# The loops of the relation aggregation written out, with VectorE's bucket numbers read one group ahead

## The chip, the cores and the metric

The kernel runs on one core of a Trainium2 chip, as a single launch that executes two graph layers one after the other. What is measured is the device time in microseconds from the start to the end of that launch. The kernel is written by hand for the five engines: TensorE (PE), VectorE (DVE), ScalarE (ACT), GpSimd (POOL) and SyncE (SP). Each engine has its own instruction stream, and the streams meet in semaphores.

## The reference, cut to what matters

The change lies in one stage of the second layer: the sum over edges by relation, and, on the same engines in the same loop, the linear-attention block that runs beside it.

```python
# relation aggregation (L1_gnn): 53,125 edges, 6 relations, 3,125 nodes, 256 features
transformed = einsum('ni,rio->rno', xn, W) + b[:, None, :]
msgs = transformed[edge_types, src]
agg = zeros((6, 3125, 256)).at[edge_types, dst].add(msgs)     # -> sT in the kernel

# mixing block (L1_mix), per node tile of 125 rows
q = elu(xn @ Wq) + 1;  msg = (q KV) / (q . ksum) @ Wm;  msg = layernorm(msg)
h = relu(concat([xn, msg]) @ W1) @ W2
x = x + ... + xn + layernorm(h)
```

Everything ahead of this stage (the sorting of the edges, the first layer, the product `transformed`) and behind it (attention over the six relations, the experts) stays as it is.

## The kernel before, in words

The stage is `aggregate_and_mix` (L1668 to L1901). An earlier stage sorts the edges into 150 buckets, one for each pair of a node tile (25 of them) and a relation (6), and lays them out as 576 tiles of 128 edges. The table `tab` holds the edge's source row and its place in the bucket, and the row `tb` holds, for each tile, the number of the bucket it belongs to. A bucket ends in a partly filled tile, and the tiles past the last bucket hold no edges at all; their source row is 0.

Two tiles form a group (G = 2), twelve groups form a round (GR = 12), so there are 24 rounds. For each tile:

- POOL gathers 128 rows of `transformed` into one of four group buffers (L1706). It waits until TensorE has used the buffer four groups ago (`used`).
- DVE makes a one-hot matrix of 128 x 125 from the tile's places (`one_hot`, L1759). It does so two groups ahead.
- PE multiplies the gathered rows with the one-hot matrix into PSUM (`sums`, L1847), in two buffers of one group each. It waits for the gather, for the one-hot and for the buffer (`added`).
- DVE adds the product onto the bucket's columns of `sT` (`add_group`, L1768). Which columns these are is only known from the table, so DVE first reads two bucket numbers from `tb` into registers.

Between the groups stands one step of the mixing block for the next node tile (`mix(r + 1, g)`): its steps for g = 0, 1, 2, 4, 5, 6, 8, 10 and 11 pass the work around PE, DVE and ACT. After group 5 DVE finishes a layer norm (L1808), PE transposes its result (L1874, group 6), ACT copies it, and PE runs the large product `hid` (L1881, group 8).

The order of each engine is fixed by hand: DVE does `add_group(g)` and then `mix(r + 1, g)`; PE does `sums(r, g)` and then `mix(r + 1, g)`. On PE, ACT and SP the 24 rounds are one hardware loop (`Fori`, L1898, L1749, L1723); on DVE 23 rounds are a loop (L1834) and the last is written behind it. POOL's stream is written out already.

In a loop the round number is a register. So the value that a wait asks for, the column of `tab` that a one-hot uses, the address of `tb` and the addresses of `lift` and `drop` (L1792) are worked out by small register instructions of the engine's sequencer. The read of the numbers is the helper `tile_numbers` (L475, its load is recorded at L478):

```python
return nc.values_load_multi_w_load_instructions(
    tb[0:1, bass.ds(first, count)], engines=(kind,), min_val=0, max_val=None, ...)[1]
```

Two other stages read such numbers: `aggregate_and_rank` (L552), written out, four numbers at the start of each group, and a stage around L1219 to L1225, written out, four numbers one group ahead. Two stages read one number at a time inside a loop (L2457 on DVE, L2440 on PE).

Of the kernel before, what the change touches and what calls it, by code (L numbers as in the profile page):

```python
# [474 lines left out]
def tile_numbers(nc, eng, tb, first, count):  # L475

    kind = {"vector": mybir.EngineType.DVE, "tensor": mybir.EngineType.PE}[eng]
    return nc.values_load_multi_w_load_instructions(  # L478
        tb[0:1, bass.ds(first, count)], engines=(kind,), min_val=0, max_val=None,
        skip_runtime_bounds_check_because="a bucket is a count of starts below the tile")[1]  # L480
# [1187 lines left out]
def aggregate_and_mix(nc, ph, cn, so, source, acc, w, kept, x_d, xT_d, out_d):  # L1668

    G, NG, GR = 2, 4, 12  # L1670
    tiles, tab = so.tiles, so.tab
    rounds = tiles // (G * GR)
# [26 lines left out]
    with nc.Block() as block:  # L1699
# [9 lines left out]
        @block.sync  # L1709
        def _(sp):  # L1710
            def fetch(t):
                sp.wait_ge(h_made, t + 1)
                sp.dma_start(xTt[:, :, :], xT_d[:, bass.ds(t, 1), :, :].rearrange("p a k f -> p (a k) f")).then_inc(xT_in, 16)
                sp.wait_ge(based, t + 1)
                sp.dma_start(xt[:, :], one(rows(x_d)[:, bass.ds(t, 1), :])).then_inc(x_in, 16)

            def store(t):
                sp.wait_ge(y_ready, t + 2)
                sp.dma_start(one(rows(out_d)[:, bass.ds(t, 1), :]), y[:, :]).then_inc(stored, 16)
            sp.sem_inc(h_made, 1)  # L1720
            sp.sem_inc(based, 1)
            fetch(0)
            with sp.Fori(0, rounds) as r:  # L1723
                fetch(r + 1)
                store(r)
            store(rounds)
            sp.wait_ge(stored, 16 * NT + 16)

        @block.scalar
        def _(act):  # L1730
            def mix(t, g):
                if g == 0:
                    act.wait_ge(lowered, t + 1)
                    nc.scalar.activation(low[:, :, :], low[:, :, :], ACT.Exp).then_inc(exped, 1)
                if g == 4 or g == 10:
                    i = g // 10
                    act.wait_ge(var_ready, t * 2 + i + 1)
                    nc.scalar.activation(sd[:, i, :], ve[:, i, :], ACT.Sqrt).then_inc(rooted, 1)
                if g == 6:
                    act.wait_ge(turned, t + 1)  # L1740
                    nc.scalar.activation(mT[:, :, :], pt[:, :, :], ACT.Copy).then_inc(mT_ready, 1)
                if g == 8:
                    act.wait_ge(h_made, t + 2)
                    for m in range(4):
                        ins = nc.scalar.activation(hr[:, m, :], hid[:, m, :], ACT.Relu, bias=w["hb"][:, m:m + 1])
                    ins.then_inc(relued, 1)
            for g in range(GR):
                mix(0, g)
            with act.Fori(0, rounds) as r:  # L1749
                for g in range(GR):  # L1750
                    mix(r + 1, g)

        @block.vector
        def _(dve):
            def one_hot(r, g, j):
                if j == 0:
                    dve.wait_ge(used[g % NG], r * (GR // NG) + (g // NG + 1))
                t = bass.ds(r * (GR * G) + g * G + j, 1)
                ins = nc.vector.tensor_scalar(hot[:, g % NG, j, :], cn["ramp"][:, 0:P], tabf[:, t, 1], 1.0, ALU.is_equal, ALU.mult)  # L1759
                if j == G - 1:  # L1760
                    ins.then_inc(hot_ready[g % NG], 1)

            def add_group(r, g, last):
                numbers = tile_numbers(nc, "vector", so.tb, r * (GR * G) + g * G, G)
                dve.wait_ge(used[g % NG], r * (GR // NG) + (g // NG + 2))
                for j in range(G):
                    a = one(acc[:, bass.ds(numbers[j], 1), :])
                    nc.vector.tensor_tensor(a, a, prod[g % 2][:, j, :], ALU.add).then_inc(summed, 1)  # L1768
                    if g + 2 < GR:
                        one_hot(r, g + 2, j)  # L1770
                    elif not last:
                        one_hot(r + 1, g + 2 - GR, j)
                    dve.wait_ge(summed, r * (GR * G) + (g * G + j + 1))
                dve.sem_inc(added[g % 2], 1)  # L1774

            def stats(t, i, src, chain):
                chain(nc.vector.bn_stats(st[:, i, :], src))
                dve.sem_inc(gate_v, 1)
                chain(nc.vector.bn_aggr(mv[:, i, :], st[:, i, :]))
                nc.vector.tensor_scalar(ve[:, i, :], mv[:, i, 1:2], EPS, None, ALU.add).then_inc(var_ready, 1)  # L1780

            def mix(t, g):

                if g == 0:
                    dve.wait_ge(q_made, t + 1)
                    nc.vector.tensor_scalar(low[:, :, :], pq[:, :, :], 0.0, None, ALU.min).then_inc(lowered, 1)
                if g == 1:
                    dve.wait_ge(exped, t + 1)
                    nc.vector.scalar_tensor_tensor(q1[:, :, :], pq[:, :, :], 0.0, low[:, :, :], ALU.max, ALU.add).then_inc(q_ready, 1)
                    dve.wait_ge(x_in, t * 16 + 16)  # L1790
                    dve.wait_ge(y_ready, t + 1)
                    nc.vector.tensor_scalar(base[:, :], xt[:, :], lift[:, bass.ds(t, 1)], drop[:, bass.ds(t, 1)],  # L1792
                                            ALU.mult, ALU.add).then_inc(based, 1)
                if g == 2:
                    chain = Chain(dve, steps, t * CH)
                    dve.wait_ge(d_made, t + 1)
                    dve.wait_ge(q_ready, t + 2)
                    chain(nc.vector.tensor_scalar(rr[:, :, :], pd[:, :, :], 1e-6, None, ALU.add))
                    chain(nc.vector.reciprocal(rr[:, :, :], rr[:, :, :]))
                    nc.vector.tensor_tensor(rr[:, :, :], q1[:, :, :], rr[:, :, :], ALU.mult).then_inc(qn_ready, 1)  # L1800
                if g == 4:
                    dve.wait_ge(o_made, t + 1)
                    stats(t, 0, po[:, 0:D], Chain(dve, steps, t * CH + 2))
                if g == 5:
                    chain = Chain(dve, steps, t * CH + 4)
                    dve.wait_ge(rooted, t * 2 + 1)
                    chain(nc.vector.reciprocal(rs[:, 0, :], sd[:, 0, :]))
                    nc.vector.tensor_scalar(ma[:, :], po[:, 0:D], mv[:, 0, 0:1], rs[:, 0, :], ALU.subtract, ALU.mult).then_inc(ma_ready, 1)  # L1808
                if g == 10:
                    dve.wait_ge(y_made, t + 1)  # L1810
                    stats(t, 1, py[:, 0:D], Chain(dve, steps, t * CH + 5))
                if g == 11:
                    chain = Chain(dve, steps, t * CH + 7)
                    dve.wait_ge(rooted, t * 2 + 2)
                    dve.wait_ge(stored, t * 16 + 16)
                    chain(nc.vector.reciprocal(rs[:, 1, :], sd[:, 1, :]))
                    chain(nc.vector.tensor_scalar(y[:, :], py[:, 0:D], mv[:, 1, 0:1], rs[:, 1, :], ALU.subtract, ALU.mult))
                    chain(nc.vector.tensor_tensor(y[:, :], y[:, :], w["g2"][:, :], ALU.mult))
                    chain(nc.vector.tensor_tensor(y[:, :], y[:, :], base[:, :], ALU.add))
                    nc.vector.tensor_tensor(y[:, :], y[:, :], w["b2"][:, :], ALU.add).then_inc(y_ready, 1)  # L1820
            for s in range(2):
                dve.sem_inc(added[s], 1)
            dve.sem_inc(stored, 16)
            for g in range(2):
                for j in range(G):
                    one_hot(0, g, j)
            for g in range(GR):
                mix(0, g)

            def one_round(r, last):  # L1830
                for g in range(GR):
                    add_group(r, g, last)
                    mix(r + 1, g)
            with dve.Fori(0, rounds - 1) as r:  # L1834
                one_round(r, False)
            one_round(rounds - 1, True)

        @block.tensor
        def _(pe):
# [55 lines left out]
            pe.sem_inc(y_ready, 1)  # L1895
            for g in range(GR):
                mix(0, g)
            with pe.Fori(0, rounds) as r:  # L1898
                for g in range(GR):
                    sums(r, g)  # L1900
                    mix(r + 1, g)  # L1901
# [808 lines left out]
```

## Time and profile before

| | us |
|---|---|
| median of 3 runs | 4787.1 (4783.79 to 4789.54) |
| the profiled execution, device time | 4790.5 |
| its span, first to last instruction | 4788.8 |
| the stage of the change, first one-hot to last store chain | 2518 to 3466 |
| mean granted TensorE clock | 0.80 of full speed |

Over the whole span PE is busy 3315.9 us (69%), DVE 2511.3 us (52%), POOL 2152.3 us (45%) and ACT 920.5 us (19%). The kernel is a chain of stages with barriers between them, so a stage's share of the time is read from its own stretch, and the busy shares of the whole say little about it.

### The profile page before, as it was taken

How to read it: one execution, taken by the hardware profiler on the slowest of the kernel's cores; microseconds unless marked ns; L12 is line 12 of the kernel's file. 1: busy time of each engine (PE TensorE's matmuls, PEld its weight loads, DVE VectorE, ACT ScalarE, POOL GpSimd, SP SyncE). 2: the span in 40 equal slices, each digit the busy share in tenths (PEclk: the TensorE clock that was granted, in tenths of full speed). 3: DMA queues.
4: the chain of work that ended last, by engine and by line, in shares of the span. 5: the costliest groups of instructions: out<-in, count | busy, mean ns of one | idle time of the engine just before them, and what ended most of it. 6: DMA issues, size and time to landing. Idle time of an engine off the chain costs nothing. (4 is left out here: it accounts for less than half of the span.)

```text
span 4788.8 us, 70744 instructions
## 1 busy us (share of the span) xinstructions
PE 3315.9 (69%) x17840; PEld 2584.3 (54%) x17841; DVE 2511.3 (52%) x7717; ACT 920.5 (19%) x2171; POOL 2152.3 (45%) x2212
## 2 busy tenths in 40 slices
PE   1755627666438997672976777776699999457695
PEld 0543314444338886441445666666567777457684
DVE  4457938888618887566345656665523333222001
ACT  0300000000014552210111111111033333034342
POOL 2756757777567772454725666665400000000102
PEclk7977759888659998555987777777699999678897
DMA  1100013333402222002332333338700000230112
GB/s 54 24 6 4 2 45 100 101 106 105 96 3 37 43 42 54 21 2 107 106 102 84 93 94 95 95 93 84 75 8 5 5 5 5 88 123 5 44 32 70
DMA packets 198691, 271.22 MB, mean 57 GB/s; under 512 B 75437, under 2 KB 159517, under 8 KB 197107
## 3 DMA queue, kind: packets, MB, share of 16 engines
q0 software_dynamic: 91392, 145.04, 15.2%
q1 hardware_dynamic: 107111, 124.13, 8.2%
q8 instruction: 62, 1.02, 0.1%
q14 instruction: 126, 1.03, 0.1%
HBM read 203.13 MB, written 65.82 MB: 56 GB/s over the span
## 5 line engine op out<-in xcount | busy, mean ns | idle before, releaser
L1706 POOL DMA_INDIRECT r_gath<-transformed,tab_c x576 | 549.5, 954 | 392.9 <-PE r_prod L1847 252.7
L224 POOL DMA_INDIRECT table_wc<-wc_rec,wc_addr x416 | 410.1, 986 | 375.9 <-issue 124.3
L1847 PE MATMUL r_prod<-r_hot,r_gath 128*128 128x125 f32 x2304 | 416.4, 345 | 193.2 <-DVE r_hot L1759 142.7
L224 POOL DMA_INDIRECT table_ka<-ka_rec,ka_addr x416 | 405.8, 975 | 245.8 <-issue 125.2
L531 POOL DMA_INDIRECT ag_gath<-support,ka_tab x448 | 426.5, 952 | 178.1 <-issue 135.7
L1847 PEld LDWEIGHTS r_prod<-r_hot,r_gath 128*128 128x128 f32 x2304 | 382.2, 253 | 226.9 <-DVEq L1774 122.4
L2420 POOL DMA_INDIRECT by_expert<-f_nodes,f_pos x25 | 29.6, 1183 | 957.5 <-DVE f_pos L2395 950.2
L1768 DVE TENSOR_TENSOR r_sT<-r_sT,r_prod 128x250 f32 x576 | 239.5, 416 | 355.3 <-issue 168.8
L683 PE MATMUL ag_prod<-ag_gath,ag_hot 128*125 128x256 f32 x896 | 283.7, 472 | 188.8 <-DMA ag_gath<-support,ka_tab 185.5
L1234 DVE SCALAR_TENSOR_TENSOR bm_acc<-bm_pen,b_ge,bm_acc 128x125 bf16 x1152 | 325.3, 345 | 44.0 <-DVE bm_acc L1234 15.1
L683 PEld LDWEIGHTS ag_prod<-ag_gath,ag_hot 128*125 128x125 f32 x896 | 196.3, 229 | 265.8 <-DMA ag_gath<-support,ka_tab 226.5
L1185 POOL DMA_INDIRECT b_ge<-gat_rows,kb_tab x288 | 282.9, 982 | 91.7 <-issue 87.5
L1971 PE MATMUL r_pqk<-r_sc_T,r_w 128*128 128x375 f32 x800 | 264.8, 489 | 17.7 <-ACT r_sc_T L2040 17.6
L556 DVE TENSOR_TENSOR x<-x,ag_prod 125x256 f32 x448 | 188.3, 420 | 100.5 <-PE ag_prod L683 67.8
L1110 PE MATMUL bm_hid<-xT,bu_w 128*128 128x125 f32 x1600 | 197.7, 278 | 52.4 <-PEq L64 52.4
L1110 PEld LDWEIGHTS bm_hid<-xT,bu_w 128*128 128x128 f32 x1600 | 197.6, 195 | 57.9 <-issue 52.5
L156 ACT ACT_TABLE_LOAD x4 | 5.1, 1283 | 1136.5 <-PEq L64 1136.5
L1120 PE MATMUL bm_y<-bu_w,bm_hT 128*125 128x256 f32 x800 | 195.5, 388 | 34.5 <-DVE bm_ys L1139 34.2
L2252 PE MATMUL f_hid<-f_rT,f_w 128*128 128x128 f32 (+1 forms) x1824 | 218.0, 278 | 1.9 <-ACT f_rT L2278 1.9
L2252 PEld LDWEIGHTS f_hid<-f_rT,f_w 128*128 128x128 f32 x1824 | 213.4, 194 | 4.4 <-ACT f_rT L2278 2.8
L1971 PEld LDWEIGHTS r_pqk<-r_sc_T,r_w 128*128 128x128 f32 x800 | 152.3, 193 | 116.2 <-ACT r_sc_T L2040 17.8
L546 DVE TENSOR_SCALAR ag_hot<-ramp,ka_tab 128x125 f32<-128x125 f32 x448 | 163.3, 366 | 36.8 <-PEq L64 36.8
(547 smaller groups left out, 6328.4 us busy)
## 6 DMA issues: line engine op xcount, KB each, us to landing
transformed<-c_tr SPq DMA_DIRECT2D x75, 250.0 KB
expert_out<-bm_ys SPq DMA_DIRECT2D x100, 125.0 KB
r_gath<-transformed,tab_c POOLq DMA_INDIRECT x576, 2.8
f_wd<-in_L_ffn_Wd_dram SPq DMA_DIRECT2D x8, 1024.0 KB
ag_gath<-support,ka_tab POOLq DMA_INDIRECT x448
table_ka<-ka_rec,ka_addr POOLq DMA_INDIRECT x416
table_wc<-wc_rec,wc_addr POOLq DMA_INDIRECT x416, 3.3
e_y_head<-expert_out SPq DMA_DIRECT2D x1, 6500.0 KB
```

Source lines behind the costliest of these rows:

```text
L224: nc.gpsimd.indirect_dma_start(self.table, bass.IndirectOffsetOnAxis(ap=self.addr[:, c:c + 1], axis=0), self.rec[:, c, :], None).then_inc( ...
L531: nc.gpsimd.indirect_dma_start(gath[:, b, t % G, :], None, source, bass.IndirectOffsetOnAxis(ap=tab[:, t, 0:1], axis=0)).then_inc(gathered ...
L683: ins = nc.tensor.matmul(prod[k % 2][j // 2][0:P, j % 2, :], hot[:, g, j, :], gath[:, g, j, :], start=True, stop=True)
L1110: ins = self.nc.tensor.matmul(self.hid[n % 2][:, m, :], self.w1[:, e, k, m * 128:(m + 1) * 128], self.xT[:, k, t, :], start=(k == 0), stop ...
L1120: ins = self.nc.tensor.matmul(self.y[n % 2][:, 0:D], self.hT[:, n % 2, m, :], self.w2[:, n % N_EXP0, m, :], start=(m == 0), stop=(m == sel ...
L1185: nc.gpsimd.indirect_dma_start(ge[:, t, :], None, source, bass.IndirectOffsetOnAxis(ap=tab[:, t, 0:1], axis=0)).then_inc(gathered[g], 16)
L1234: nc.vector.scalar_tensor_tensor(a, pen[:, t % NP, :], ge[:, t, 16 + h:17 + h], a, ALU.subtract, ALU.min).then_inc(least, 1)
L1706: nc.gpsimd.indirect_dma_start(gath[:, b, t % G, :], None, source, bass.IndirectOffsetOnAxis(ap=tab[:, t, 0:1], axis=0)).then_inc(gathered ...
L1768: nc.vector.tensor_tensor(a, a, prod[g % 2][:, j, :], ALU.add).then_inc(summed, 1)
L1847: ins = nc.tensor.matmul(prod[g % 2][:, j, h * P:(h + 1) * P], gath[:, b, j, h * 128:(h + 1) * 128], hot[:, b, j, :], start=True, stop=True)
L1971: ins = nc.tensor.matmul(pqk[i % 2][:, :], w[:, k, c * 128:(c + 1) * 128], sc_T[:, s, k, 3 * P * hh:3 * P * (hh + 1)], start=(k == 0), sto ...
L2252: ins = nc.tensor.matmul(self.hid[s][m // 4][:, m % 4, :], self.w1[:, k, m * 128:(m + 1) * 128], self.rT[:, k, :], start=(k == 0), stop=(k ...
```

## The change

In the body of `aggregate_and_mix` the hardware loops of SP, ACT, DVE and PE become Python loops, so that all 24 rounds are written out as straight code. `add_group` takes the two bucket numbers from a list `ahead`, which was filled one group earlier, and reads the next group's two numbers before it waits for `used`. The first pair is read at the start of DVE's stream.

```diff
-            with sp.Fori(0, rounds) as r:
+            for r in range(0, rounds):
                 fetch(r + 1)
                 store(r)
...
-            with act.Fori(0, rounds) as r:
+            for r in range(0, rounds):
                 for g in range(GR):
                     mix(r + 1, g)
...
+            ahead = [tile_numbers(nc, "vector", so.tb, 0, G)]
+
             def add_group(r, g, last):
-                numbers = tile_numbers(nc, "vector", so.tb, r * (GR * G) + g * G, G)
+                numbers = ahead.pop()
+                k = r * GR + g + 1
+                if k < rounds * GR:
+                    ahead.append(tile_numbers(nc, "vector", so.tb, k * G, G))
                 dve.wait_ge(used[g % NG], r * (GR // NG) + (g // NG + 2))
                 for j in range(G):
                     a = one(acc[:, bass.ds(numbers[j], 1), :])
...
-            with dve.Fori(0, rounds - 1) as r:
+            for r in range(0, rounds - 1):
                 one_round(r, False)
             one_round(rounds - 1, True)
...
-            with pe.Fori(0, rounds) as r:
+            for r in range(0, rounds):
                 for g in range(GR):
                     sums(r, g)
                     mix(r + 1, g)
```

## Rows read from the trace of the kernel before

**Rows 1.** Groups by line in the stage, 2515 to 3465 us; busy, mean | idle before.

```profile
L1706 POOL DMA_INDIRECT r_gath<-transformed,tab_c x576 | 549.5, 954 | 392.9 <-PE r_prod L1847 252.7 <-issue 129.4 <-POOLq L64 10.8
L1768 DVE TENSOR_TENSOR r_sT<-r_sT,r_prod 128x250 f32 x576 | 239.5, 416 | 355.3 <-issue 168.8 <-PE r_prod L1847 148.7 <-DVE r_sT L1768 0.7
```

**Rows 2.** Timeline of all engines from 2900 us, one round: start, length, [idle <-releaser].

```profile
2900.04 1.22 PE L1874 MATMUL r_pt<-ident,r_ma 125*128 125x125 f32 x4 [2.38 <-DVE r_ma L1808]
...
2901.06 3.62 PE L1847 MATMUL r_prod<-r_hot,r_gath 128*128 128x125 f32 x16
...
2908.89 1.95 PE L1847 MATMUL r_prod<-r_hot,r_gath 128*128 128x125 f32 x16
...
2910.28 0.41 DVE L1768 TENSOR_TENSOR r_sT<-r_sT,r_prod 128x250 f32 x1 [3.17 <-PE r_prod L1847]
...
2912.53 0.41 DVE L1768 TENSOR_TENSOR r_sT<-r_sT,r_prod 128x250 f32 x1 [0.90 <-issue]
...
2920.22 0.41 DVE L1768 TENSOR_TENSOR r_sT<-r_sT,r_prod 128x250 f32 x1 [1.02 <-issue]
...
2922.60 0.42 DVE L1768 TENSOR_TENSOR r_sT<-r_sT,r_prod 128x250 f32 x1 [0.57 <-issue]
...
2932.30 0.42 DVE L1768 TENSOR_TENSOR r_sT<-r_sT,r_prod 128x250 f32 x1 [0.98 <-issue]
...
2937.59 1.22 PE L1874 MATMUL r_pt<-ident,r_ma 125*128 125x125 f32 x4 [2.38 <-DVE r_ma L1808]
```

**Rows 3.** Timeline of PE, the same transposes in two early rounds.

```profile
2600.82 1.22 PE L1874 MATMUL r_pt<-ident,r_ma 125*128 125x125 f32 x4 [2.38 <-DVE r_ma L1808]
2637.83 1.22 PE L1874 MATMUL r_pt<-ident,r_ma 125*128 125x125 f32 x4 [2.39 <-DVE r_ma L1808]
```

**Rows 4.** Busy time by stretch; the last three figures: PEclk, DMA share, GB/s.

```profile
3200.00:3240.00 40.00, 29.03 (x165) 26.84 (x166) 24.16 (x72) 5.28 (x11) 23.38 (x25) 0.76 0.33 94
3250.00:3290.00 40.00, 28.82 (x167) 25.75 (x165) 24.19 (x72) 4.90 (x10) 24.44 (x27) 0.79 0.82 83
3340.00:3380.00 40.00, 29.62 (x150) 26.30 (x150) 22.13 (x67) 4.90 (x10) 21.05 (x22) 0.67 0.87 84
```

**Rows 5.** Waits between 3290 and 3465 us: total, times, longest.

```profile
PE r_prod L1847 <- DMA r_gath<-transformed,tab_c: 50.1, 34, 2.7
```

**Rows 6.** Sequencer instructions of DVE by line, 2600 to 3240 us: ns min/median/max.

```profile
L478 DVEq TENSOR_LOAD <-tb_c x206: 523/528/542, 2600.3 to 3239.7; - x103
L478 DVEq FUSED_REGOPS  x189: 53/53/53, 2600.2 to 3239.7; - x189
L1765 DVEq ALU_OP  x34: 45/45/45, 2606.0 to 3232.3; - x34
L1834 DVEq COMPARE_BRANCH  x17: 56/56/56, 2619.1 to 3219.2; - x17
```

**Rows 7.** The loads of `tile_numbers` in the stages with four numbers and with one.

```profile
L478 DVEq TENSOR_LOAD <-ka_tb x112: 339/343/612, 713.3 to 1272.1; - x112
L478 DVEq TENSOR_LOAD <-f_tb x32: 303/305/326, 4463.8 to 4727.5; - x32
```

**Rows 8.** Timeline of DVE, the stage that reads its numbers a group ahead.

```profile
1504.97 0.87 DVE L1234 SCALAR_TENSOR_TENSOR bm_acc<-bm_pen,b_ge,bm_acc 128x125 bf16 x3 [0.45 <-ACT bm_pen L1194]
```

**Rows 9.** Queues that bring code, written-out stage, 700 to 1280 us: packets, MB, share.

```profile
q14 instruction: 33, 0.27, 0.1%
q8 instruction: 12, 0.20, 0.1%
```

**Rows 10.** The same for 2600 to 3240 us, inside the loops.

```profile
q14 instruction: 3, 0.02, 0.0%
```

**Rows 11.** Timeline of DVE inside a group of that written-out stage.

```profile
818.95 0.42 DVE L556 TENSOR_TENSOR x<-x,ag_prod 125x256 f32 x1 [0.43 <-issue]
```

**Rows 12.** Busy time by stretch inside one round; third figure from the end: PEclk.

```profile
2938.00:2943.50 5.50, 5.50 (x27) 5.50 (x27) 2.63 (x9) 0.38 (x1) 2.11 (x3) 0.50 0.17 48
2944.00:2948.00 4.00, 4.00 (x39) 4.00 (x38) 0.79 (x3) 1.13 (x4) 1.46 (x3) 1.00 0.35 91
```

## The prediction

> **What bounds the kernel now.** I read the groups by line first, for the stage alone. POOL's gathers, 576 of 0.95 us, leave it idle for 392.9 us of some 945, and DVE's adds wait 168.8 us for "issue" and 148.7 us for the product [rows 1]. So the largest idle time ahead of the adds is time in which DVE waits for nobody: its sequencer is at work. Then I followed one round in the timeline of all engines [rows 2]. From the transposes at 2900.04 to the same ones at 2937.59 it takes 37.55 us, and two parts make it up.
>
> The PE part runs from the transposes to the add of group 9 at 2910.28. It is 10.2 us: PE waits for nothing and works through the transposes, the sums of groups 7 and 8 (3.62 us), the large product `hid` and the sums of group 9, while DVE's add stands idle for 3.17 us and is released by PE. The DVE part runs from there to the next transposes, 27.3 us: the adds of groups 10, 11 and 0 to 5 come one after the other, each released by "issue", with the mixing steps between them, and PE in its turn waits for DVE (2.38 us ahead of the transposes). Only what shortens one of these two parts shortens a round; POOL, ACT and SP are on neither.
>
> The rounds aren't all alike. From 2600.82 to 2637.83 one took 37.0 us [rows 3], later ones 37.55. And near 3245 us the gathers change: DMA's share goes from 0.33 to 0.82 and 0.87 while the bytes per second fall from 94 to 83 [rows 4]; the tiles past the last bucket all read row 0. A round's bytes then take 37.55 x 94 / 84 = 42 us, 3.5 us a group, and PE's sums wait 50.1 us for gathers there [rows 5]. From the first add at 2546.6 us to 3245 there are (3245 - 2547) / 37.4 = 18.7 rounds; the other five rounds are paced by the gathers, and nothing that DVE gains is kept in them.
>
> **The change part by part.** I price a register instruction by two adds. Ahead of group 10's add there is a read with its address instruction, idle 0.90 us; ahead of group 4's there is besides the instruction of 45 ns that works out a wait's value, idle 0.98 [rows 2, 6]. So an instruction of about 50 ns costs some 0.09 us of DVE's path, a little more than its own length.
>
> What the written-out code removes from the DVE part, for each round:
> - the address instruction (53 ns) ahead of the read, 7 groups (group 0 has none of its own): 7 x 0.09 = 0.63 us;
> - the wait value of L1765 for group 4: 0.09 us;
> - the loop's end ahead of group 0: its idle time is 1.02 us, with the branch, against 0.57 ahead of group 1 [rows 2, 6], which itself will be 0.48 without its address instruction: 0.54 us;
> - wait values and addresses inside the mixing steps (L1785, L1797, L1806, L1814, L1790, L1792). Where the vector unit is still busy with the instruction before, part is hidden; I take three at 0.05, one at 0.09 and the pair around L1792 at 0.12: 0.36 us.
>
> Together 1.6 us. The register instructions ahead of the one-hots (24 for each round) are worth nothing: the one-hot starts behind an add of 0.41 us, which covers them; without that cover each would cost 0.09. Those of PE, ACT and SP lie beside a busy PE or a waiting engine: nothing, too.
>
> The read itself is the open price. It is the same number of reads, at the same place of DVE's stream: behind the last step of the group before, ahead of the wait for `used`. Being one group early helps only if the sequencer goes on while the load is under way. The nearest row speaks against it: the stage that reads a group ahead still has 0.45 us idle at a group's start [rows 8], its load of 0.34 us and a register instruction (the profile names ACT as the releaser there, so this isn't clean). I take the load as blocking, wherever it stands. Its length is 528 ns for two numbers at an address in a register; four numbers at a fixed address take 343, one number in a loop 305 [rows 6, 7]. The one number's address is in a register as well, so the form of the address isn't what makes 528; the second number is. I take 528 ns as unchanged, the row that it is nearest to, and keep 343 (a gain of 8 x 0.19 = 1.5 us a round) as the other end.
>
> The Trainium skill, page "Runtime: NRT & Kernel Launch", section "Instruction fetch mechanics", puts a register load at about 200 ns for each register. The step from one number to two, 305 to 528 ns, agrees with it; four numbers in 343 ns don't [rows 6, 7].
>
> Straight code has to be brought in. In the loops it was resident: 3 packets of code in 640 us [rows 10]. In the written-out stage DVE's kind of queue brought 33 packets for 448 tiles [rows 9], one for each 14 tiles, and inside a group of it an add stands 0.43 us late for "issue" where its neighbours have no idle time at all [rows 11]. A round has 24 tiles and the mixing steps, but less register work than now: I take 1.5 such stalls of 0.36 us, a fifth of them in the PE part: 0.4 us on the path. Bounds: 0 and 0.7.
>
> The same section of the Trainium skill's runtime page says that crossing a boundary of the instruction memory is mostly hidden. The row has 0.43 us in the open [rows 11], so the row decides. By the page the 0.4 us would be nothing and the forecast 7 us lower.
>
> Then the PE part. PE's clock is at 1.2 GHz from the transposes on (0.50 between 2938.0 and 2943.5) and at 2.4 GHz from 2944.0 (1.00) [rows 12]; sixteen matmuls take 3.62 us at the one level and 1.95 at the other [rows 2]. The part has 6.2 us at 1.2 GHz, so it would be 10.2 - 3.1 = 7.1 us wholly fast and 10.2 + 4.0 = 14.2 wholly slow. The same instructions took 37.0 us in an early round and 37.55 in the settled ones [rows 2, 3], so the length of the slow stretch depends on how the rounds fall. A shorter round has less idle PE time in it. I take the 0.5 us by which the early round was shorter.
>
> The sum for each round: 1.6 - 0.4 + 0.5 = 1.7 us, a round of 35.9. Of the 18.7 rounds ahead of 3245 us 18 hold a whole path and gain, and the piece that is left about 0.9 us: 18 x 1.7 + 0.9 = 31.5 us. The groups behind 3245 us gain nothing; what is late next there is the gather. The first read, ahead of the one-hots at the start, lies beside the first loads: nothing. Against the profiled execution 4790.5 - 31.5 = 4759.0; the median of the runs lies 3.4 us below that execution, so 4756.
>
> **The rivals.** (a) The read gets shorter or is hidden. For it: it is the change's second half, and the row of four numbers shows a read of 343 ns. Against: rows of one and two numbers, above. With 343 ns a round gains 1.7 + 1.5 = 3.2 us: 18 x 3.2 + 1.7 = 59, so 4728. Wholly hidden it would be 8 x 0.53 = 4.2 us on top of 1.7, near 4680; POOL's floor, 24 gathers at 0.95 us [rows 1] and about 0.3 of issue between them, some 30 us a round, would just allow it.
>
> (b) The change does what it says and nothing is left. The rise of PE's clock would have to come 2.4 us later behind the transposes than now, each of them costing half a microsecond: the PE part goes from 10.2 to 11.4 and eats the 1.2 us of DVE. For it: the early and the settled rounds show that such a shift happens by itself. Time 4787, give or take 9.
>
> (c) Slower. It is the same mechanism at its end: the whole PE part at 1.2 GHz, 14.2 us, which costs 4.0 - 1.2 = 2.8 us a round and 50 us in all: 4837. It decides from a rise 3.5 us later on. Against it: PE has more work in the same time when the round gets shorter, and nothing in the PE part itself changes. Code for PE comes as well (12 packets in the written-out stage [rows 9]), and a stall in the PE part would work the same way; PE's sequencer is ahead of its matmuls there, so I give it little.
>
> **How the numbers follow.** The forecast 0.65; (a) 0.17; (b) 0.11; (c) 0.07. A measurement of this kernel tells some 0.2%, 9.6 us, from no change. The forecast's own range is 4738 to 4774 (with stalls of code from 0 to 0.7 us, and the PE part's term from 0 to 1.0). The range of 80% takes in (a) at 343 ns and stops short of (b): 4718 to 4776. Faster 0.82, same 0.11, slower 0.07.
>
> **What would show it.** If right: the read still takes about 528 ns and the idle time ahead of the adds of groups 1, 2 and 3 is near 0.48 us in place of 0.57; group 0's as well in place of 1.02; about 1.5 times a round an add stands 0.3 to 0.4 us later; many packets of code in the stage; settled rounds near 35.9 us; and the last five rounds still near 42 us. Wrong, if a read near 343 ns shows, or an idle time near zero ahead of an add (then the sequencer goes on under a load), or if PE's clock rises more than a microsecond sooner or later behind the transposes than 6.2 us, or if POOL or a gather releases PE's sums ahead of 3180 us.

## The result and the profile after

| | before | after |
|---|---|---|
| median of 3 runs, us | 4787.1 | 4735.3 (4733.8 to 4738.8) |
| span of the profiled execution, us | 4788.8 | 4733.6 |

The ratio is 0.9894, with a 95% interval of 0.9871 to 0.9916: 51.8 us less. The forecast was 4756, with a saving of 31.5 us, which was too small by some 20. The time lies inside the 80% range (4718 to 4776) and below the range that the forecast gave itself (4738 to 4774).

The page of the changed kernel, with the groups that answer to [rows 1] (the add now stands at L1773, the sums at L1852, `hid` at L1886 and the transposes at L1879, five lines further down) and the queues that bring code:

```profile
PE 3273.4 (69%) x17840; PEld 2548.7 (54%) x17841; DVE 2516.4 (53%) x7717; ACT 919.4 (19%) x2171; POOL 2151.5 (45%) x2212
q8 instruction: 91, 1.49, 0.1%
q14 instruction: 160, 1.31, 0.1%
L1706 POOL DMA_INDIRECT r_gath<-transformed,tab_c x576 | 548.8, 953 | 344.7 <-PE r_prod L1852 192.2
L1773 DVE TENSOR_TENSOR r_sT<-r_sT,r_prod 128x250 f32 x576 | 239.5, 416 | 309.3 <-PE r_prod L1852 149.4
```

DVE's adds have lost 46 us of idle time (355.3 to 309.3), while the part that waits for the product looks the same (148.7 and 149.4). That is a sum over two stretches that behave differently. The adds from 2600 us to the transposes of round 18, before and after, and then the adds from there on, before and after:

```profile
L1768 DVE TENSOR_TENSOR r_sT<-r_sT,r_prod 128x250 f32 x408 | 169.7, 416 | 238.3 <-issue 132.6 <-PE r_prod L1847 78.4
L1773 DVE TENSOR_TENSOR r_sT<-r_sT,r_prod 128x250 f32 x405 | 168.4, 416 | 190.1 <-issue 100.6 <-PE r_prod L1852 68.7
...
L1768 DVE TENSOR_TENSOR r_sT<-r_sT,r_prod 128x250 f32 x132 | 54.8, 415 | 99.5 <-PE r_prod L1847 67.0 <-issue 24.0 <-DVE r_sT L1768 0.7
L1773 DVE TENSOR_TENSOR r_sT<-r_sT,r_prod 128x250 f32 x132 | 54.8, 415 | 101.4 <-PE r_prod L1852 74.3 <-issue 19.0 <-DVE r_sT L1773 0.7
```

In the first stretch, some 17 rounds, the adds lose 32 us of "issue", the sequencer's own time, and 9.7 us of waiting for the product. In the last rounds the wait for the product grows by 7.3 us and takes back what "issue" loses. POOL, which paces nothing in the first stretch, has shed 48 us of idle time.

The timeline of DVE in one round, the adds that answer to [rows 2] (group 9 first, then 10, 11, 0, 1, 2 and 4), start, length and idle time ahead:

```profile
2916.83 0.42 DVE L1773 TENSOR_TENSOR r_sT<-r_sT,r_prod 128x250 f32 x1 [1.96 <-PE r_prod L1852]
...
2919.00 0.41 DVE L1773 TENSOR_TENSOR r_sT<-r_sT,r_prod 128x250 f32 x1 [0.81 <-issue]
...
2922.19 0.42 DVE L1773 TENSOR_TENSOR r_sT<-r_sT,r_prod 128x250 f32 x1 [0.93 <-issue]
...
2926.15 0.41 DVE L1773 TENSOR_TENSOR r_sT<-r_sT,r_prod 128x250 f32 x1 [0.46 <-issue]
...
2928.38 0.42 DVE L1773 TENSOR_TENSOR r_sT<-r_sT,r_prod 128x250 f32 x1 [0.49 <-issue]
...
2930.71 0.42 DVE L1773 TENSOR_TENSOR r_sT<-r_sT,r_prod 128x250 f32 x1 [0.28 <-issue]
...
2937.38 0.41 DVE L1773 TENSOR_TENSOR r_sT<-r_sT,r_prod 128x250 f32 x1 [0.82 <-issue]
```

Ahead of group 0 the idle time went from 1.02 to 0.46 us, ahead of group 1 from 0.57 to 0.49, of group 4 from 0.98 to 0.82, of group 10 from 0.90 to 0.81. The register work is gone, and the read, of 0.53 us, is still there in each of them. The load itself, as in [rows 6]:

```profile
L478 DVEq TENSOR_LOAD <-tb_c x200: 522/528/955, 2600.5 to 3178.2; - x100
```

The transposes in the timeline of PE, which answer to [rows 2, 3]:

```profile
2873.78 1.22 PE L1879 MATMUL r_pt<-ident,r_ma 125*128 125x125 f32 x4 [2.56 <-DVE r_ma L1813]
2908.09 1.22 PE L1879 MATMUL r_pt<-ident,r_ma 125*128 125x125 f32 x4 [2.57 <-DVE r_ma L1813]
2942.51 1.22 PE L1879 MATMUL r_pt<-ident,r_ma 125*128 125x125 f32 x4 [2.54 <-DVE r_ma L1813]
2978.21 0.71 PE L1879 MATMUL r_pt<-ident,r_ma 125*128 125x125 f32 x4 [2.57 <-DVE r_ma L1813]
```

Rounds of 34.31, 34.42 and 35.70 us, where before had 37.55 each time. They don't settle: over six rounds the length goes 34.3, 34.4, 35.7, 34.7, 34.4, 34.6 and starts again. The windows of PE show what differs (us, PE busy, then the other engines; third figure from the end: PEclk), first the round of 2908.09, then that of 2942.51, and a stretch of rounds:

```profile
2908.00:2911.00 3.00, 2.92 (x13) 2.92 (x14) 1.26 (x5) 0.38 (x1) 0.63 (x1) 0.50 0.31 87
2911.50:2914.00 2.50, 2.50 (x25) 2.50 (x25) 1.56 (x6) 0.00 (x0) 1.89 (x3) 1.00 0.19 52
2942.50:2948.50 6.00, 5.99 (x28) 6.00 (x29) 3.01 (x10) 0.38 (x1) 2.74 (x4) 0.50 0.23 70
2949.00:2952.00 3.00, 3.00 (x29) 3.00 (x28) 0.30 (x2) 0.45 (x2) 1.14 (x2) 1.00 0.35 104
```

```profile
2600.00:3180.00 580.00, 425.80 (x2619) 390.54 (x2618) 380.67 (x1119) 82.62 (x168) 381.74 (x402) 0.82 0.36 103
```

PE is as busy in either, and the clock rises from 1.2 to 2.4 GHz 3.1 us behind the transposes in the one and 6.2 behind them in the other, as in every settled round of before [rows 12]. The PE part is 8.75 us in the one and 10.24 in the other.

Where the 55.2 us between the two spans lie: from the transposes of round 0 to those of round 18 it took 673.7 us before (2564.26 to 3237.96) and 625.7 after (2560.72 to 3186.41), so 48.0 come from these 18 rounds. 3.5 lie ahead of them, 3.7 behind. From the transposes of round 18 to the last add it is 224.9 us before and 225.2 after: nothing, in five rounds of about 42.

### The profile page after: what moved, and what is told of

Read it like the earlier page. It is cut to its first block and busy times, and to the rows that moved or that the text cites. A ratio compares the mean times of both kernels' runs of the same rounds, so it can differ in the third digit from the quotient of the medians.

```text
span 4733.6 us, 68618 instructions
## 1 busy us (share of the span) xinstructions
PE 3273.4 (69%) x17840; PEld 2548.7 (54%) x17841; DVE 2516.4 (53%) x7717; ACT 919.4 (19%) x2171; POOL 2151.5 (45%) x2212
## 5 line engine op out<-in xcount | busy, mean ns | idle before, releaser
L1852 PE MATMUL r_prod<-r_hot,r_gath 128*128 128x125 f32 x2304 | 401.7, 336 | 169.4 <-DVE r_hot L1759 113.2
L1852 PEld LDWEIGHTS r_prod<-r_hot,r_gath 128*128 128x128 f32 x2304 | 368.6, 245 | 203.1 <-issue 132.2
L1773 DVE TENSOR_TENSOR r_sT<-r_sT,r_prod 128x250 f32 x576 | 239.5, 416 | 309.3 <-PE r_prod L1852 149.4
```

The lines of the kernel that those rows point to most:

```text
L1852: ins = nc.tensor.matmul(prod[g % 2][:, j, h * P:(h + 1) * P], gath[:, b, j, h * 128:(h + 1) * 128], hot[:, b, j, :], start=True, stop=True)
```

## The experiments

All ratios are to the kernel before, with a 95% interval. For each run I worked out the two parts of a round from the timeline as the prediction has them: the PE part from the transposes to the first add of group 9, the DVE part from there to the next transposes. Means of rounds 4 to 17, in us; the round is the sum of the two; "rise" is from the transposes to the rise of PE's clock.

| run | ratio | DVE part | PE part | round | rise |
|---|---|---|---|---|---|
| before | | 27.31 | 10.22 | 37.5 | 6.2 |
| after | 0.9894 (0.9871 to 0.9916) | 25.60 | 9.16 | 34.8 | 4.2 |
| own_read | 0.9886 (0.9869 to 0.9902) | 25.58 | 9.09 | 34.7 | |
| dve_only | 0.9893 (0.9877 to 0.9910) | 25.63 | 9.23 | 34.9 | |
| late_read | 0.9795 (0.9779 to 0.9812) | 23.59 | 8.84 | 32.4 | |
| four_numbers | 0.9785 (0.9768 to 0.9801) | 22.80 | 9.01 | 31.8 | |
| loop_four | 0.9866 (0.9850 to 0.9883) | 23.92 | 10.22 | 34.1 | 6.2 |
| filler_double | 0.9977 (0.9967 to 0.9987) | 27.11 | 9.68 | 36.8 | 5.1 |
| loop_filler | 1.0005 (0.9995 to 1.0014) | 28.24 | 9.30 | 37.5 | 4.2 |
| spread_rows | 0.9845 (0.9829 to 0.9862) | 25.76 | 9.29 | 35.0 | |
| four_late | 0.9713 (0.9696 to 0.9729) | 21.63 | 8.83 | 30.5 | |
| four_late_spread | 0.9577 (0.9560 to 0.9593) | 21.51 | 8.75 | 30.3 | |

### Each group's numbers read in its own group

All loops stay written out; only the read ahead is undone.

```diff
-            ahead = [tile_numbers(nc, "vector", so.tb, 0, G)]
...
-                numbers = ahead.pop()
-                k = r * GR + g + 1
-                if k < rounds * GR:
-                    ahead.append(tile_numbers(nc, "vector", so.tb, k * G, G))
+                numbers = tile_numbers(nc, "vector", so.tb, r * (GR * G) + g * G, G)
```

> All loops written out as in the changed kernel, but each group reads its own two numbers where it read them before the change. My theory: the sequencer stands still for the 528 ns of the load wherever the load is, and the load one group ahead stands at the same place of the stream, so reading ahead is worth nothing: rounds of 34.9 us on average as in the changed kernel, 4735 us within 4, idle ahead of the adds of groups 0, 1 and 3 near 0.46 to 0.49 us. Rival: the reading ahead is what gave the gain beyond the register work; then each of the 8 reads of the DVE part shows up as some 0.1 us more idle time or over, the round is 36 us or more and the time 4755 or more.

Measured: 0.9886, the round 34.7 us beside 34.8 of after. The load and the adds of groups 0 and 1:

```profile
L478 DVEq TENSOR_LOAD <-tb_c x200: 522/528/624, 2601.4 to 3178.9; - x100
```

```profile
2926.06 0.41 DVE L1768 TENSOR_TENSOR r_sT<-r_sT,r_prod 128x250 f32 x1 [0.47 <-issue]
...
2928.37 0.42 DVE L1768 TENSOR_TENSOR r_sT<-r_sT,r_prod 128x250 f32 x1 [0.58 <-issue]
```

The idle times are 0.47 and 0.58 beside 0.46 and 0.49 of after; the 0.58 is this round's, and over rounds 4 to 17 the mean ahead of group 1 is 0.49. That the numbers are read one group ahead is worth nothing: the sequencer stands for the whole load, and it stands at the same place.

### The read behind the last one-hot of a group

Still one group ahead and two numbers, but the read is issued behind the second one-hot instead of ahead of the wait for `used`, so that DVE's vector unit has work queued while the sequencer stands.

```diff
-                if k < rounds * GR:
-                    ahead.append(tile_numbers(nc, "vector", so.tb, k * G, G))
                 dve.wait_ge(used[g % NG], r * (GR // NG) + (g // NG + 2))
...
+                    if j == G - 1 and k < rounds * GR:
+                        ahead.append(tile_numbers(nc, "vector", so.tb, k * G, G))
```

> The changed kernel with the read of the next group's numbers moved behind the group's last one-hot, ahead of the wait for the last add. If the sequencer is held by the load but the vector unit is not, the load of 528 ns now lies beside an add of 415 ns and a one-hot of 280 ns: idle ahead of the adds of groups 0, 1 and 3 falls from 0.46 to under 0.15 us, the DVE part by about 8 x 0.42 = 3.4 us, the round from 34.9 to some 31.5 and the time to about 4675 (POOL's floor of 24 gathers of 1.25 us is 30.1). Rival: one group ahead already hid what can be hidden, then the round stays at 34.9 and the time at 4735.

Measured: 0.9795, a round of 32.4. The load is as long as ever. The adds of groups 10 and 11, which stood idle for 0.81 and 0.73 us (0.93 with a stall) in after:

```profile
L478 DVEq TENSOR_LOAD <-tb_c x214: 522/529/1082, 2601.1 to 3177.5; - x107
```

```profile
2926.50 0.41 DVE L1771 TENSOR_TENSOR r_sT<-r_sT,r_prod 128x250 f32 x1 [0.44 <-issue]
...
2929.09 0.42 DVE L1771 TENSOR_TENSOR r_sT<-r_sT,r_prod 128x250 f32 x1 [0.15 <-issue]
```

The DVE part loses 25.60 - 23.59 = 2.0 us over its eight groups, on average 0.25 of the 0.53 that a read takes. So the vector unit does work on while the sequencer waits. But 0.42 for each was expected, and a round of 31.5. From add to add groups 10, 11, 0, 4 and 5 are shorter by 0.36 to 0.39 us, groups 2 and 3 by 0.16 and 0.19, and group 1 by nothing. One part of the miss can be seen: in the group ahead of the first of these rows the second add ends at 2925.87 us, the load that was issued beside it only at 2926.05, and the sequencer's wait for that add stands behind the load. The rest was not separated.

The rounds settle in pairs here, with the clock's rise 4.8 and 3.0 us behind the transposes by turns.

### Four numbers in one read

Every second group reads four numbers, for itself and the next, in its own place and not ahead.

```diff
...
+                if g % 2 == 0:
+                    ahead[:] = tile_numbers(nc, "vector", so.tb, (r * GR + g) * G, 2 * G)
+                numbers = ahead[g % 2 * G:]
```

> The changed kernel, but one read of four numbers ahead of every even group serves two groups, and nothing is read ahead. If the length of a load goes by how many numbers it brings and in what shape, as the rows of 343 ns for four and 528 for two say, the load is 343 ns and the DVE part loses 4 x 0.19 + 4 x 0.58 = 3.1 us of 25.6; the round goes to some 31.8 us and the time to about 4680. Rival: a load costs by each register, then four cost about 950 ns, every other group saves 0.58 and the rest lose 0.42: 0.6 us a round less, 4725.

```profile
L478 DVEq TENSOR_LOAD <-tb_c x108: 339/343/355, 2605.9 to 3177.9; - x108
```

Measured: 0.9785. In the DVE part eight loads of 0.528 (4.22 us) become four of 0.343 (1.37 us), which is 2.85 us less; the part lost 25.60 - 22.80 = 2.80. Four numbers take less than two, each in a single load. The Trainium skill, page "Runtime: NRT & Kernel Launch", section "Instruction fetch mechanics", has about 200 ns for each register: the step from one number (305 [rows 7]) to two (528) agrees, and 343 for four doesn't. Why the load of two is the longest no run here tells. In some rounds the whole PE part runs at a granted clock of 1.00, and it takes 7.49 us (the round from 2747.70 us, for one).

### The loops kept, with four numbers

The kernel before with its loops and one such read per two groups; the address is still in a register.

```diff
-                numbers = tile_numbers(nc, "vector", so.tb, r * (GR * G) + g * G, G)
+                if g % 2 == 0:
+                    both[:] = tile_numbers(nc, "vector", so.tb, r * (GR * G) + g * G, 2 * G)
+                numbers = both[g % 2 * G:]
```

> The kernel before, all hardware loops kept, but one read of four numbers for two groups, its address in a register. Two questions. First, is the length of a load set by its numbers or by the form of its address: by the numbers it is near 343 ns, by the form near 528 or more. Second, the clock: the code stays resident, so no code stall disturbs the rounds. With 343 ns the DVE part loses some 3.1 us, to 24.2, and the rounds settle at equal lengths near 34.1, ratio 0.987. Rival for the clock (the PE part stays 10.2 as in the kernel before, whatever the round): 34.4 us; with the short PE part of 9.15 of the changed kernel: 33.4, ratio 0.984.

The load, and the transposes of three rounds:

```profile
L478 DVEq TENSOR_LOAD <-tb_c x102: 340/344/347, 2604.0 to 3177.3; - x102
```

```profile
2899.64 1.22 PE L1878 MATMUL r_pt<-ident,r_ma 125*128 125x125 f32 x4 [1.86 <-DVE r_ma L1812]
2933.76 1.22 PE L1878 MATMUL r_pt<-ident,r_ma 125*128 125x125 f32 x4 [1.83 <-DVE r_ma L1812]
2967.90 1.22 PE L1878 MATMUL r_pt<-ident,r_ma 125*128 125x125 f32 x4 [1.86 <-DVE r_ma L1812]
```

Measured: 0.9866, in an interval that overlaps that of after. A change of three lines gives at least what writing out all loops gives. The load of 344 ns has its address in a register, so the form of the address doesn't set its length. The DVE part fell by 3.39 us: 2.85 for the loads, some 0.36 for four address instructions at 0.09, and 0.18 that I can't assign. The rounds settle at 34.13 and the PE part is 10.22 us, to the hundredth that of before, though the round is 3.4 us shorter.

### Only DVE written out

The loops of SP, ACT and PE are kept as before.

```diff
-            for r in range(0, rounds):
+            with sp.Fori(0, rounds) as r:
...
-            for r in range(0, rounds):
+            with act.Fori(0, rounds) as r:
...
-            for r in range(0, rounds):
+            with pe.Fori(0, rounds) as r:
```

> Only DVE's loop is written out (with the numbers read one group ahead); PE, ACT and SP keep their hardware loops. Theory: the register work of these three lies beside busy or waiting engines, so the round is 34.9 us as in the changed kernel, DVE part 25.6 and PE part 9.2 on average, ratio to the kernel before 0.989. Rival: part of the gain is PE's, then the round is 36 us or more and the ratio 0.993 or more.

Measured: 0.9893, after 0.9894. The DVE part is 25.63, the PE part 9.23, and the rounds vary between 34.3 and 35.9 as after's do. Writing out the loops of the three other engines is worth nothing, and the shorter PE part doesn't come from PE's own stream either: it comes with DVE's.

### DVE's time given back

Two memsets of an unused tile in each round of the changed kernel, at the head of the mixing steps of groups 0 and 2.

```diff
                 if g == 0:
+                    nc.vector.memset(filler[:, :], 0.0)
...
                 if g == 2:
+                    nc.vector.memset(filler[:, :], 0.0)
```

> The changed kernel with two memsets of an unused tile in DVE's part of each round (ahead of the steps of groups 0 and 2 of the mixing block), 0.87 us each, 1.74 us in all: as much as the DVE part became shorter. Theory: the PE part is short in the changed kernel (9.15 us against 10.24) because of how PE's clock falls in a shorter round, and not because of PE's own stream. Then the DVE part is back at 27.3 us, the PE part goes back to 10.2 with a rise of the clock 6.2 us behind the transposes, the round to 37.5, and the time to that of the kernel before within 5 us. Rival: PE's written-out loop shortens its part; then it stays near 9.2, the round is 36.5 and the time 0.4% under the kernel before.

The memset, and the transposes of three rounds:

```profile
2767.31 0.93 DVE L1791 MEMSET r_filler<- 128x1040 f32 x1 [0.20 <-issue]
```

```profile
2858.51 1.22 PE L1882 MATMUL r_pt<-ident,r_ma 125*128 125x125 f32 x4 [2.51 <-DVE r_ma L1816]
2895.86 1.22 PE L1882 MATMUL r_pt<-ident,r_ma 125*128 125x125 f32 x4 [2.86 <-DVE r_ma L1816]
2932.98 1.21 PE L1882 MATMUL r_pt<-ident,r_ma 125*128 125x125 f32 x4 [1.71 <-DVE r_ma L1816]
2969.35 0.71 PE L1882 MATMUL r_pt<-ident,r_ma 125*128 125x125 f32 x4 [2.08 <-DVE r_ma L1816]
```

Measured: 0.9977. The DVE part is back at 27.11, 0.2 below before's, yet the round is 36.8 and not 37.5: 0.5 of the difference is the PE part, 9.68 in place of 10.22. Its rounds go 37.35, 37.12, 36.37. Neither the theory (10.2, 37.5) nor its rival (9.2, 36.5) held; the PE part lies between them. So the saving of 2.8 us a round has two parts, and the shorter PE part doesn't follow from the length of the DVE part alone: rounds in this code don't settle where before's settle.

### The same work added to the loops of before

One memset of 0.93 us a round in the kernel before, at the head of the mixing step of group 2.

```diff
                 if g == 2:
+                    nc.vector.memset(filler[:, :], 0.0)
```

> The kernel before, loops kept, with one memset of an unused tile (0.92 us on the vector unit) in DVE's part of every round. Theory: PE's clock rises at a moment that belongs to the rhythm of the rounds, so a DVE part that is 0.9 us longer is met by a rise that comes some 1.7 us sooner behind the transposes: the PE part falls from 10.24 to about 9.4, the rounds settle at 37.55 again and the time is that of the kernel before, within 4 us. Rival: the PE part is fixed, the round is 38.45 and 18.7 of them cost 17 us, ratio 1.0035.

```profile
2935.78 0.93 DVE L1796 MEMSET r_filler<- 128x1040 f32 x1 [0.20 <-issue]
```

```profile
2909.83 1.21 PE L1876 MATMUL r_pt<-ident,r_ma 125*128 125x125 f32 x4 [1.63 <-DVE r_ma L1810]
2947.39 1.22 PE L1876 MATMUL r_pt<-ident,r_ma 125*128 125x125 f32 x4 [1.63 <-DVE r_ma L1810]
2984.93 1.21 PE L1876 MATMUL r_pt<-ident,r_ma 125*128 125x125 f32 x4 [1.62 <-DVE r_ma L1810]
```

Measured: 1.0005 (0.9995 to 1.0014), no difference. The DVE part is longer by 0.93 us, just the memset, the PE part shorter by 0.92, and the rounds settle at 37.55 as before's do. The clock rises 4.2 us behind the transposes in place of 6.2. Work on the path, in the part that waits for nobody, cost nothing. So the two parts of a round are not independent. No rule by the length of the DVE part comes out of it, though: the three kernels with loops have a DVE part of 23.92, 27.31 and 28.24 us and a rise at 6.2, 6.2 and 4.2.

### Where the last rounds go

The empty places of the edge table, whose source row was 0, get the rows 0 to 127, a different one for each partition. The rows that they gather are multiplied by an all-zero one-hot, so what is computed is the same.

```diff
+                chain(nc.vector.tensor_scalar(s.tab[:, :, 0], cn["ramp"][:, 0:T], 0.0, cn["part"][:, 0:1], ALU.mult, ALU.add))
```

> The changed kernel, but the empty places of the relation table point at the source rows 0 to 127, by lane, and not all at row 0; their one-hot is zero as before, so they add nothing. If it is the one row that slows the gathers of the last five rounds, these run at the pace of the others: 60 groups of 3.5 us become 2.9, some 36 us less, 4699 us, and the DMA share of those rounds falls from 0.87 to 0.36. Rival: the gathers slow down for another reason (the place in the table, other transfers): no change, 4735.

A stretch behind 3245 us, which answers to [rows 4] (last two figures: DMA share and GB/s), and the gathers' queue there, of after first and then of this run (packets, MB, share of 16 engines):

```profile
3250.00:3290.00 40.00, 29.02 (x173) 26.35 (x172) 25.25 (x74) 4.90 (x10) 25.73 (x28) 0.81 0.32 96
```

```profile
q0 software_dynamic: 1083, 2.95, 77.2%
```

```profile
q0 software_dynamic: 1248, 3.41, 27.8%
```

Measured: 0.9845. From the transposes of round 18 to the last add it is 188.6 us in place of 225.2; the rounds there are 34.5 to 35.9 like all others. The same gathers move more bytes with a third of the engines' time when they don't all read one row. The cause that the prediction gave for the slow tail, the one row that they all read, is shown.

### The findings together

One read of four numbers for two groups, issued behind the last one-hot of every second group, on top of the changed kernel; and the same with the empty places spread, in both edge tables.

```diff
...
+                    if j == G - 1 and g % 2 and k < rounds * GR:
+                        ahead.extend(tile_numbers(nc, "vector", so.tb, k * G, 2 * G))
```

> Both ways to a cheaper read together: one load of four numbers for two groups (343 ns), issued behind the last one-hot of the odd group ahead. The two gains overlap: a late load hides some 0.45 us behind the add, so the remaining 343 ns disappear nearly whole. From the kernel with four numbers (DVE part 22.7 us) four heads on the path lose about 0.3 us each: DVE part 21.5, round between 30.3 (POOL's floor of 24 gathers at 1.25 us is 30.1) and 31, ratio to before 0.974. Rival: POOL or a gather releases PE already and the round stays at 31.8, ratio 0.978.

> The same with the empty places of both edge tables pointing at rows 0 to 127 in place of row 0. The last five rounds run like the others, some 5 x 11 = 55 us less than the 42 us rounds, and the end of the first layer's aggregation, whose table is filled the same way, loses some 5 to 10 us: ratio to before near 0.961, 4595 us on this chip's scale of 4779. Rival: the fast rounds were only possible with few gathers late, then the ratio stays above 0.968.

The waits of the sums of the first, and a stretch of the second beside after's 0.82 and 103 GB/s:

```profile
L1852 PE MATMUL r_prod<-r_hot,r_gath 128*128 128x125 f32 x2304 | 388.0, 329 | 130.4 <-DMA r_gath<-transformed,tab_c 69.8 <-DVE r_hot L1759 60.5
```

```profile
2600.00:3180.00 580.00, 458.54 (x2974) 423.16 (x2975) 430.14 (x1285) 94.75 (x192) 439.28 (x460) 0.87 0.41 118
```

Measured: 0.9713 and 0.9577, a median of 4589.4 us for the second beside 4788.9 for the kernel before on the same chip. The DVE part of 21.63 us is 1.17 below that of four_numbers. In the first the gathers of row 0 are what PE waits for most, since the slow tail is still there; in the second they are nearly gone (4.0 us in all). POOL, which had paced nothing, now paces the rounds: its gathers wait only 4.9 us for PE between 2562 and 3090 us of the first (103.9 in after, to 3180 us), and 24 gathers of 0.95 us with 0.30 of issue between them are 30.0 us, beside rounds of 30.5 and 30.3. Less work on DVE would gain little more here.

## Why the prediction was right, and where not

**Which parts set the time: right.** The round is the DVE part and the PE part, one behind the other, and what was taken off DVE's sequencer shortened it. The loops of PE, ACT and SP gave nothing (dve_only), and in after neither POOL nor a gather releases PE's sums between 2562 and 3180 us (they wait 102.5 us there for one-hots).

**The read: right.** 528 ns unchanged and blocking wherever it stands; the read one group ahead gives nothing (own_read). The other end of that term, 343 ns, is real, but belongs to four numbers in one load. The step holds. One thing the prediction didn't use: the sequencer stands, the vector unit doesn't, and late_read won 0.25 us a group from that.

**The register work: 1.6 us taken, about 1.8 found.** The loop's end (0.54 taken, 0.56 found ahead of group 0), the address instruction (0.09; 0.08 and 0.09 ahead of groups 1 and 10) and L1765's value (0.18 for both ahead of group 4; 0.16) were right. Too small was the pair of addresses around L1792, taken at 0.12 with its read's address at 0.09. In before the add of group 2 was idle for 0.57 us:

```profile
2925.35 0.42 DVE L1768 TENSOR_TENSOR r_sT<-r_sT,r_prod 128x250 f32 x1 [0.57 <-issue]
```

Now it is 0.28, and from group 1's add to group 2's it takes 2.33 us in place of 2.75. Without register work ahead of it that step's instruction overlaps the one before (it starts at 2930.02, the other ends at 2930.11; in before it started 0.03 behind), so the gain was 0.42 and not 0.21.

**Stalls of code: 0.4 us taken, 0.1 found; mis-sized.** There are as many as I took: the queue q14 brought 32 packets between 2600 and 3240 us, 1.7 a round of 34.8 (3 packets before [rows 10]), and DVE's sequencer has three pauses of 0.36 us in every two rounds (the second add of group 6, for one, is idle for 0.49 us in one round and 0.13 in the next). But nearly all fall where the sequencer would have waited, or where the vector unit has work. One shows: ahead of group 11 it is 0.93 us in one round and 0.73 in the next, so the DVE part is 25.67 and 25.47 by turns, 0.1 on average. The Trainium skill, page "Runtime: NRT & Kernel Launch", section "Instruction fetch mechanics", calls the cost of crossing a boundary of the instruction memory "mostly hidden". I let the one row of the other stage decide [rows 11], and here the trace agrees with the page.

**The PE part: 0.5 us taken, 1.1 found; the largest mis-sized term, and its reason fell.** I took the shorter early round as a sign that a shorter round has less idle PE time and a shorter slow stretch. loop_four has a round 3.4 us shorter and the PE part of before to the hundredth (10.22). The prediction named a rise more than a microsecond away from 6.2 us as a sign of its being wrong, and that sign showed: 4.2 us on average, 3.1 in some rounds. It also forecast settled rounds near 35.9 us; they are 34.8 on average and don't settle. What the runs show in its place: the PE part is about 7.15 us plus half the time to the rise of the clock (before 7.15 + 3.1 = 10.2, after 7.15 + 2.1 = 9.2, filler_double 7.15 + 2.55 = 9.7, loop_filler 7.15 + 2.1 = 9.3). In the three kernels with loops the rounds settle at one place, 6.2 us or 4.2; in after, with DVE written out, the rise keeps moving between 3.1 and 6.2, and in late_read it goes between 3.0 and 4.8 by turns. That the stalls of code, which alternate between two rounds, keep it moving fits this, but no run has straight code without them, so it isn't shown. What decides where a loop settles isn't shown either. Of the 2.8 us a round the 1.7 of the DVE part thus have their cause shown; for the 1.1 of the PE part the runs show the earlier rise and that it comes with DVE's written-out stream, and its cause stays open.

**The tail: right.** Nothing gained in the last five rounds, and the repeated row is the cause (spread_rows).

**The sum.** 1.8 of register work, less 0.1, is 1.7 for the DVE part; with 1.1 of the PE part 2.8 us a round, where I had 1.6 - 0.4 + 0.5 = 1.7. Over the rounds 0 to 18 the trace has 48.0 us, 2.67 each, since the first rounds of before were shorter too. The 3.5 us ahead and 3.7 behind lie almost wholly in stages that the change doesn't touch, and the runs of before alone differ by 5.8. Rival (a) had 4728, nearer to the time than the forecast, by a mechanism that didn't occur: a coincidence of the size. The measured time lies within the 80% range because that range reached down to rival (a); the forecast's own terms, with their bounds, ended at 4738, and what carried the time past them was the PE part, by a reason that the prediction didn't have. Rivals (b) and (c) had the clock's rise move the wrong way.

## What to carry to other kernels

Ask what a sequencer does while it waits: reading a value earlier in the program gains nothing if the load holds the sequencer, but issuing it behind vector work hides part of it (0.25 of 0.53 us here), and one load of four numbers is cheaper than one of two. Before writing out a loop, price its register work from the idle times ahead of its instructions: here the whole of it on four engines gave what three lines gave with the loop kept. Where PE's clock changes level within a round, a microsecond more or less in one part may be taken or given by the other, so add a filler of known length before trusting a sum of parts.

## What I had not expected of the hardware

- 0.93 us of vector work added to each of 24 rounds, on the path, changed nothing (1.0005, 0.9995 to 1.0014): PE's clock rose 2.0 us sooner behind the transposes, and the PE part was 0.92 us shorter.
- A load of four numbers takes 343 ns, one of two 528, with its address fixed or in a register alike.
- Gathers whose 128 rows are all the same one take 77% of the DMA engines' time for 2.95 MB; with different rows they take 28% for 3.41 MB in the same 40 us.
- Straight code costs DVE's sequencer 1.5 pauses of 0.36 us a round, yet its path only 0.1 us.
